# Two sum layers and an attention layer on a graph: who stores the line of scores, when its broadcast is issued, and where three waits stand

## The chip, the cores and the metric

The kernel runs on one core of a Trainium2 chip. The metric is the device time of one execution in microseconds (us). The engines of a core run their own instruction streams and meet at semaphores: TensorE (PE, with its weight loads as PEld), VectorE (DVE), ScalarE (ACT), GpSimd (POOL) and SyncE (SP), which here only issues DMAs. A small "q" behind an engine's name in a row marks an instruction that its sequencer handles, such as the issue of a DMA.

## The reference, cut to what matters

The graph has 6250 nodes with 128 features, and 106250 edges (50000 drawn pairs in both directions and a loop for every node), each with 32 features of its own.

```python
# block 1: three layers of sums
for l in range(3):
    m = concatenate([x[src], x[dst], edge_attr], axis=1) @ Wm[l].T + bm[l]
    x = leaky_relu(segment_sum(m, dst), 0.01)
x = leaky_relu(x, 0.01)
x = layernorm(x0 + x)
# block 2: attention
h = x @ W;  a_src = h @ att_src;  a_dst = h @ att_dst
e = leaky_relu(a_src[src] + a_dst[dst], 0.2)
alpha = softmax of e over the edges of each dst
out = segment_sum(alpha[:, None] * h[src], dst) + bias
x = layernorm(x + out)
```

## The kernel before

Nodes stand in 49 blocks (`NB`) of 128 rows (`P`). A sum over the edges of a node is a product with a matrix of counts, `counts`, in DRAM: how often node i is a source of node j. For a few of the edges (the ones that have a place of their own) the rows of the source nodes are gathered by indirect DMA and summed by a product with one-hots. Numbers are held as two 16-bit parts, high and low ("halves"), whose sum is precise.

The columns of the result are worked off in quads: `NQA` = 13 quads of up to four blocks in each layer, `Q` counting through two layers (`NQ2` = 26) and `q` within one; the last quad has two blocks. The counts of a quad are read in `PC` = 7 pieces (`read(Q, c)`, SyncE, L1205: 128 x 3 x 896, 672 KB), each multiplied by TensorE at L1634.

The program is a row of blocks, one after the other; a block ends when every engine has come to its end. The stages of this execution:

- up to 549: the counts are built and sum layer 0 is computed.
- the block with `l == 1`, 549 to 1219, holds sum layers 1 (549 to 858) and 2 (to 1207). In each quad: dense products (L1634), then gathered edge rows (GpSimd L1064) and their product (TensorE L1612); ScalarE copies the sums (L1134/L1135); TensorE multiplies by the weights (L1557 to L1559); ScalarE copies y (L1145); VectorE makes the layer's output (L1350, L1364); TensorE transposes it (L1567). In layer 2 follow the residual addition and layernorm (VectorE L1369 to L1383, ScalarE's square root L1159), x1 and its store (L1162), h and `hrow` (ScalarE L1164), the store of `table_h` (L1115, helper `keep_h`), the two dot products with the attention vectors (VectorE L1394/L1397), the exponentials (ScalarE L1101/L1102) and the weighted rows in two halves: high by ScalarE (L1107), low by VectorE (`weigh_low`, L1467), stored by SyncE (`keep_weighted`, L1219) for the gathers of the attention.
- two blocks of the kind `l != 1` and others of which nothing is taken (to 1225).
- the attention block, 1225 to 1702. Its units are (quad, piece, 3 or 4 of the 7 blocks), 14 to a quad (`NM`). For a unit ScalarE computes the steps from the row of `a_dst` (L2240), VectorE masks them with the counts (L2076) and makes the rest (L2079), and TensorE multiplies (L2191). GpSimd gathers the rows of the single edges (L2027).
- two more blocks of which the short way is taken, without work, to the end of the span.

The first four attention pieces are loaded at the end of the `l == 1` block (L1243), the rest from L2007.

Names of the change. The *row table* `ztab[1]` (`rows_hi_lo` in rows) holds the halves of layer 1's input; SyncE stores it in seven parts at the start of the block (L1226), and GpSimd's first gather of layer 1 waits for all. The *line* is `a_dst` of all nodes, written in two parts from ScalarE's copies of a transposed tile (`keep_line`, L1122: 47 and 2 blocks) to DRAM by SyncE (L1248, L1256), and read back into all partitions as the *row* (`row`, which lies in `feat`) by broadcasts (L1250, L1251, L1258). Unit 0 of the attention needs three blocks of it (`row_in`), the second quad all (`rest_in`).

`resid` is the residual's tile of layer 2. ScalarE loads it (L1143, in the last quad SyncE, L1239). Both the x1 store and the `table_h` store count on one semaphore, so that the load waits for both:

```python
if k == 2 and q:
    exponentials(q - 1)
if k == 2 and q < NQA - 1:
    if q:
        act.wait_ge(last_stored, 32 * q)
    act.dma_start(resid[:, a:z, :], ...).then_inc(res_got, 16)
act.wait_ge(y_ps, Q + 1)
nc.scalar.copy(feat[:, at], bank[3][:, w]).then_inc(lin, 1)
```

What sets the order is the order of the code on each engine; DMAs of one engine go out in the order of its instructions.

## Time and profile before

| | |
|---|---|
| median of 3 runs | 1706.32 us (1705.52 to 1709.78) |
| profiled execution | 1709.55 us |
| its span | 1707.8 us |
| mean granted TensorE clock | 0.94 of full speed |
| TensorE busy | 1484.0 us, 87% (weight loads 1112.6 us, 65%) |
| VectorE busy | 1167.0 us, 68% |
| ScalarE busy | 848.5 us, 50% |
| GpSimd busy | 1075.2 us, 63% |
| DMA | 386.66 MB, 226 GB/s in the mean |

The span is the stretch that the records cover; the time of the execution is a little longer. The busy shares are means over stages with different limits, so a change in one stage has to be read from that stage: the stretches, waits and single instructions below are of the profiled execution, in us from the start of its span.

### The profile page before, as it was taken

What the parts mean: (1) busy time and instruction counts of PE and PEld (TensorE: products, weight loads), DVE (VectorE), ACT (ScalarE), POOL (GpSimd) and SP (SyncE); (2) the same over time, 40 slices, a digit from 0 to 9 for tenths busy, and PEclk for the clock granted to TensorE, in tenths of its full rate; (3) what the DMA queues carried; (4) which work ended last, traced back from release to release, by engine and by line L of the source; (5) the groups of instructions that cost most, each with busy time, mean ns of one, the idle gap of its engine ahead of it and who ended that gap; (6) DMA issues with size and microseconds to landing.
All of it is one profiled execution on the core that took longest, in us unless ns stands there. A gap on an engine that the chain in (4) does not pass through costs nothing. (4 is left out here: it accounts for less than half of the span.)

```text
span 1707.8 us, 30399 instructions
## 1 busy us (share of the span) xinstructions
PE 1484.0 (87%) x11517; PEld 1112.6 (65%) x11517; DVE 1167.0 (68%) x2471; ACT 848.5 (50%) x1748; POOL 1075.2 (63%) x970
## 2 busy tenths in 40 slices
PE   5388888988897899999898999997299999999995
PEld 4266777767675455555555555555188888888884
DVE  7799999999996411111112545545489999999996
ACT  3356666666665200000001222223488888888885
POOL 6378887888882377777737777673255566555650
PEclk9789999999898899999998999998599999999998
DMA  5356767766665989888687999994666676766661
GB/s 159 110 204 214 260 234 244 255 232 211 247 230 190 353 261 287 263 275 265 194 264 217 293 299 282 287 274 118 210 210 202 206 226 216 211 200 200 211 195 44
DMA packets 209448, 386.66 MB, mean 226 GB/s; under 512 B 22117, under 2 KB 179891, under 8 KB 204172
## 3 DMA queue, kind: packets, MB, share of 16 engines
q1 hardware_dynamic: 137280, 258.29, 46.1%
q0 software_dynamic: 39584, 107.06, 20.4%
q10 hardware_dynamic: 32428, 19.24, 3.7%
q8 instruction: 95, 1.56, 0.4%
q14 instruction: 61, 0.50, 0.1%
HBM read 299.21 MB, written 85.29 MB: 225 GB/s over the span
## 5 line engine op out<-in xcount | busy, mean ns | idle before, releaser
L1064 POOL DMA_INDIRECT shared<-rows_hi_lo,edge_pairs x432 | 429.5, 994 | 219.9 <-issue 118.6
L2191 PE MATMUL bank<-weighted,shared 128*128 128x258 f16 x2352 | 394.0, 274 | 0.0
L2191 PE MATMUL wide<-weighted,shared 128*128 128x258 f16 x1274 | 335.2, 274 | 35.0 <-DVE shared L2076 30.3
L2027 POOL DMA_INDIRECT acc<-weighted_rows,edge_pairs x188 | 220.0, 1170 | 205.3 <-issue 104.3
L2240 ACT ACTIVATE att_steps<-feat,steep_src 128x384 bf16<-128x384 f32 (+1 forms) x637 | 326.3, 590 | 37.9 <-DVE shared L2076 37.4
L904 ACT CAST count_stage<-wide 128x784 f16<-128x784 f32 x296 | 238.5, 812 | 149.1 <-PE wide L829 145.0
L868 PE MATMUL bank<-zs,count_stage 128*128 128x256 f16 x1813 | 250.7, 281 | 0.3 <-PE bank L846 0.3
L2191 PEld LDWEIGHTS bank<-weighted,shared 128*128 128x128 f16 x2352 | 229.9, 98 | 30.5
L829 PE MATMUL wide<-shared 128*128 128x196 f16 x1184 | 161.6, 264 | 66.6 <-DVE shared L738 65.3
L868 PEld LDWEIGHTS bank<-zs,count_stage 128*128 128x128 f16 x1813 | 180.1, 100 | 26.1 <-issue 0.5
L1634 PE MATMUL wide<-l_piece,weighted 128*128 128x384 f16 (+1 forms) x1092 | 185.2, 324 | 8.4 <-DMA l_piece<-counts 5.4
L1634 PE MATMUL wide<-l_piece,acc 128*128 128x384 f16 (+1 forms) x1092 | 186.8, 325 | 0.0
L688 POOL DMA_INDIRECT shared<-rows_hi_lo,edge_pairs x120 | 149.9, 1249 | 36.6 <-issue 35.1
L829 PEld LDWEIGHTS wide<-shared 128*128 128x128 f16 x1184 | 109.4, 103 | 96.1 <-DVE shared L738 88.6
L2191 PEld LDWEIGHTS wide<-weighted,shared 128*128 128x128 f16 x1274 | 123.0, 98 | 59.1 <-DVE shared L2076 33.0
L2076 DVE TENSOR_TENSOR shared<-shared,att_steps 128x1536 f16<-128x1536 f16 (+3 forms) x182 | 148.3, 815 | 15.6 <-PE bank L2191 12.5
L2079 DVE TENSOR_TENSOR shared<-shared 128x1536 f16<-128x1536 f16 (+3 forms) x182 | 149.8, 823 | 6.3
L1634 PEld LDWEIGHTS wide<-l_piece,weighted 128*128 128x128 f16 x1092 | 103.4, 100 | 77.8 <-issue 13.7
L1634 PEld LDWEIGHTS wide<-l_piece,acc 128*128 128x128 f16 x1092 | 104.8, 101 | 70.7 <-issue 15.1
L736 DVE TENSOR_TENSOR shared<-edge_keys,iota_pairs 128x1568 f16<-128x1568 f16 x148 | 143.2, 967 | 0.0
L738 DVE TENSOR_TENSOR shared<-edge_keys,iota_pairs 128x1024 f16<-128x1024 f16 x148 | 101.1, 683 | 0.0
L1145 ACT COPY feat<-wide 128x512 f32<-128x512 f32 (+2 forms) x26 | 14.6, 560 | 168.4 <-PE wide L1559 116.1
(300 smaller groups left out, 2078.4 us busy)
## 6 DMA issues: line engine op xcount, KB each, us to landing
l_piece<-counts SPq DMA_DIRECT2D x144, 672.0 KB, 5.4
shared<-counts SPq DMA_DIRECT2D x108, 672.0 KB, 4.4
counts<-count_stage SPq DMA_DIRECT2D x37, 1568.0 KB
shared<-rows_hi_lo,edge_pairs POOLq DMA_INDIRECT x552
weighted_rows<-weighted SPq DMA_DIRECT2D x11, 518.0 KB, 8.3
rows_hi_lo<-zs SPq DMA_DIRECT2D x7, 448.0 KB
rows_hi_lo<-weighted SPq DMA_DIRECT2D x7, 448.0 KB
acc<-weighted_rows,edge_pairs POOLq DMA_INDIRECT x188, 3.7
```

The source lines that it names most:

```text
L688: pool.indirect_dma_start(edge_row(g, t), None, ztab[0], bass.IndirectOffsetOnAxis(ap=gpairs[:, LG[g], t, 0:1].bitcast(U32), axis=0)).then ...
L736: nc.vector.tensor_tensor(cols[:, v, :, :, :], key[:, 0, :, :].unsqueeze(2).to_broadcast([P, BG // 2, CW, 2]), iota2[:].unsqueeze(1).to_br ...
L829: mm = nc.tensor.matmul(wide[n % 2][:, g * 256:g * 256 + CW], lows[:, b % NV, m // 2, :, m % 2], cols[:, b % NV, m // 2, :, m % 2], start= ...
L868: mm = nc.tensor.matmul(got[:, 0:2 * D], stage[:, d % NS, b * P:(b + 1) * P], zs[:, b, :, :].rearrange("p k f -> p (k f)"), start=(b == 0) ...
L904: nc.scalar.copy(to[:, u, :, :, :], wide[u % 2][:].rearrange("p (g n) -> p g n", g=UG)[:, :, 0:CW].rearrange("p g (b w) -> p g b w", w=GW) ...
L1064: pool.indirect_dma_start(rows16[:, t, :], None, ztab[k], bass.IndirectOffsetOnAxis(ap=gpairs[:, j, t, 0:1].bitcast(U32), axis=0)).then_in ...
L1634: mm = nc.tensor.matmul(bank[v][:, d0 * P:z * P], halves[k][:, b, part, :], piece_of(c)[:, 0:z - d0, h * P:(h + 1) * P], start=(b == 0 and ...
L2027: pool.indirect_dma_start(edge_row(i).bitcast(I32), None, wtab, bass.IndirectOffsetOnAxis(ap=gpairs[:, j, t, 0:1].bitcast(U32), axis=0)).t ...
L2076: nc.vector.tensor_tensor(pos, p_in, steps[:, s % NV, 0:n, 0:hn, :].rearrange("p s b n -> p s (b n)"), ALU.min).then_inc(pos_ready, 1)
L2079: nc.vector.tensor_tensor(masks[:, s % NV, 1, 0:n, 0:hn, :].rearrange("p s b n -> p s (b n)"), p_in, pos, ALU.subtract).then_inc(rest_read ...
L2191: mm = nc.tensor.matmul(bank[2 * (d + 1) + kind][:, 0:2 * HE], masks[:, s % NV, kind, d, h, :], wh[:, b, kind * 2 * HE:(kind + 1) * 2 * HE ...
L2240: st = nc.scalar.activation(steps[:, s % NV, 0:n, h, :], row_q, ACT.Relu, bias=steep_src[:, b:b + 1], scale=STEEP)
```

## The change

1. *Row table.* SyncE stores parts 0 to 3, each ahead of one of the second quad's piece reads, and ScalarE stores parts 4 to 6 after its small store of L1091 (`keep_rows`). GpSimd waits for both queues.
2. *Residual and `table_h`.* ScalarE loads the residual in every quad of layer 2 directly behind its copy of the sums, and waits for the x1 stores alone. The `table_h` stores count on a semaphore of their own (`h_stored`), awaited before `hrow` is written again.
3. *The line.* ScalarE stores both parts itself, each after its copy. In the `l == 1` block SyncE issues only the broadcast of the first three blocks. The rest of the row (46 blocks, in one broadcast) and the last two quads' table stores are issued by SyncE at the start of the attention block, ahead of its piece reads.
4. *`weigh_low`* of the last two quads is done by VectorE at the start of the attention block; TensorE waits for it in the last piece of the first quad.
5. ScalarE's first load of the attention's residual stands behind its first three steps instead of ahead of them, and waits for `h_stored`.
6. The wait for the output's stores stands in the last block instead of at the end of the attention block.

The core of the diff (helpers that only moved up in the file, `quad_blocks` and `scaled_rows`, are left out):

```diff
+        SP_STORES = 4
+
+        def keep_rows(eng, c, stored):
+
+            eng.wait_ge(lo_ready, c + 1)
+            eng.dma_start(ztab[1][c * PH * P:(c + 1) * PH * P, :].rearrange("(k p) f -> p k f", p=P),
+                          halves[1][:, c * PH:(c + 1) * PH, :, :].rearrange("p k h f -> p k (h f)")).then_inc(stored, 16)
+
+        def weigh_low(dve, q):
+
+            blocks = quad_blocks(q)
+            for kind in range(2):
+                dve.wait_ge(high_ready, 2 * q + kind + 1)
+                nc.vector.tensor_tensor(half(blocks.start, blocks.stop, kind, 1),
+                                        scaled_rows(q, kind).rearrange("p (k f) -> p k f", f=D),
+                                        half(blocks.start, blocks.stop, kind, 0), ALU.subtract).then_inc(low_ready, 1)
+
+        def keep_weighted(sp, q):
+
+            blocks = quad_blocks(q)
+            sp.wait_ge(low_ready, 2 * q + 2)
+            sp.dma_start(wtab[blocks.start * P:blocks.stop * P, :].rearrange("(k p) f -> p k f", p=P),
+                         wh_bits[:, blocks, :]).then_inc(table_out, 16)
...
-                                pool.wait_ge(ztab_out, 16 * (2 * PC + (NQA if k == 2 else 0)))
+                                pool.wait_ge(ztab_out, 16 * (PC + SP_STORES + (NQA if k == 2 else 0)))
+                                pool.wait_ge(line_out, 16 * (PC - SP_STORES))
...
+                            for c in range(SP_STORES, PC):
+                                keep_rows(act, c, line_out)
...
-                                              hrow[:, a:z, :]).then_inc(last_stored, 16)
+                                              hrow[:, a:z, :]).then_inc(h_stored, 16)
...
-                                n = a_lines[part].shape[0]
+                                b, n = part * B_END, a_lines[part].shape[0]
                                 act.wait_ge(across, part + 1)
                                 nc.scalar.copy(a_lines[part], bank[1][0:n, part * P:(part + 1) * P]).then_inc(line_ready, 1)
+                                act.wait_ge(line_ready, part + 1)
+                                act.dma_start(line_dram[b:b + n, :], a_lines[part]).then_inc(rest_in if part else line_out, 16)
...
+                                if k == 2:
+                                    if q:
+                                        act.wait_ge(last_stored, 16 * q)
+                                    act.dma_start(resid[:, a:z, :], x[rows, :].rearrange("(k p) f -> p k f", p=P)).then_inc(res_got, 16)
                                 if k == 2 and q == NQA - 1:
                                     keep_h(q - 1)
                                 if k == 2 and q:
                                     exponentials(q - 1)
-                                if k == 2 and q < NQA - 1:
-                                    if q:
-                                        act.wait_ge(last_stored, 32 * q)
-                                    act.dma_start(resid[:, a:z, :], x[rows, :].rearrange("(k p) f -> p k f", p=P)).then_inc(res_got, 16)
...
                                 act.wait_ge(h_ps, q + 1)
+                                if q:
+                                    act.wait_ge(h_stored, 16 * q)
                                 nc.scalar.copy(hrow[:, a:z, 0:D], bank[6][:, w].rearrange("p (k f) -> p k f", f=D)).then_inc(h_ready, 1)
...
-                                sp.wait_ge(lo_ready, c + 1)
-                                sp.dma_start(ztab[1][c * PH * P:(c + 1) * PH * P, :].rearrange("(k p) f -> p k f", p=P),
-                                             halves[1][:, c * PH:(c + 1) * PH, :, :].rearrange("p k h f -> p k (h f)")).then_inc(ztab_out, 16)
+                                if c < SP_STORES:
+                                    keep_rows(sp, c, ztab_out)
+                                if c:
+                                    read(1, c - 1)
+                            read(1, PC - 1)
                             for Q in range(1, NQ2):
                                 for c in range(PC):
-                                    read(Q, c)
+                                    if Q > 1:
+                                        read(Q, c)
                                     if c == 4 and 0 <= Q - 2 < NQA:
                                         keep_halves(Q - 2)
                                 if Q - 3 >= NQA:
-                                    keep_weighted(Q - 3 - NQA)
-                            keep_weighted(NQA - 3)
-                            a, z, _, _ = of_quad(NQA - 1)
-                            end = quad_blocks(NQA - 1)
-                            sp.wait_ge(last_stored, 32 * (NQA - 1))
-                            sp.dma_start(resid[:, a:z, :], x[end.start * P:end.stop * P, :].rearrange("(k p) f -> p k f", p=P)).then_inc(res_got, 16)
...
-                            line_all = line_dram.rearrange("(a b) p -> a (b p)", a=1)
-                            sp.wait_ge(line_ready, 1)
+                            sp.wait_ge(line_out, 16 * (PC - SP_STORES + 1))
                             sp.wait_ge(y_done, NQA - 1)
-                            sp.dma_start(line_dram[0:B_END, :], a_lines[0]).then_inc(line_out, 16)
-                            sp.wait_ge(line_out, 16)
                             sp.dma_start(row[:, 0:ND * P], line_all[:, 0:ND * P].partition_broadcast(P)).then_inc(row_in, 16)
-                            sp.dma_start(row[:, ND * P:B_END * P], line_all[:, ND * P:B_END * P].partition_broadcast(P)).then_inc(rest_in, 16)
-                            keep_weighted(NQA - 2)
-                            keep_weighted(NQA - 1)
-                            sp.wait_ge(line_ready, 2)
-                            sp.wait_ge(y_done, NQA)
-                            sp.dma_start(line_dram[B_END:NB, :], a_lines[1]).then_inc(line_out, 16)
-                            sp.wait_ge(line_out, 32)
-                            sp.dma_start(row[:, B_END * P:NP], line_all[:, B_END * P:NP].partition_broadcast(P)).then_inc(rest_in, 16)
...
-                            weigh_low(NQA - 2)
                             guard()
                             weigh_high(NQA - 1)
-                            weigh_low(NQA - 1)
...
+                    keep_weighted(sp, NQA - 2)
+                    keep_weighted(sp, NQA - 1)
+                    sp.wait_ge(rest_in, 16)
+                    sp.dma_start(row[:, ND * P:NP], line_all[:, ND * P:NP].partition_broadcast(P)).then_inc(rest_in, 16)
                     for g in range(NS, NQA * PC):
                         read(g)
...
+                    weigh_low(dve, NQA - 2)
+                    weigh_low(dve, NQA - 1)
...
+                            if q == 0 and c == PC - 1 and k == 0 and kind == 0:
+                                pe.wait_ge(low_ready, 2 * NQA)
...
-                    load(0)
                     act.wait_ge(row_in, 16)
                     for m in range(NV):
                         make_step(0, m)
+                    act.wait_ge(h_stored, 16 * NQA)
+                    load(0)
                     act.wait_ge(neg_ready, 1)
                     nc.scalar.activation(f[:], z[:], ACT.Exp).then_inc(f_ready, 1)
...
-                    act.wait_ge(out_stored, 16 * (NQA + 1))
                 with act.Else():
-                    act.sem_inc(s_tick, 1)
+                    with act.If(way(act)):
+                        act.wait_ge(h_stored, 16 * NQA)
...
-                    act.sem_inc(s_tick, 1)
+                    act.wait_ge(stored, 16 * (NQA + 1))
```

Three places in the order of the instructions. First, SyncE at the start of the `l == 1` block, before (`l_piece` and `shared` are the slots of the count pieces, `rows_hi_lo` is the row table):

```order
L1205 DMA l_piece<-counts 128x3x896 x6
L1205 DMA shared<-counts 128x3x896
L1226 DMA rows_hi_lo<-weighted 128x7x256 x7
L1205 DMA l_piece<-counts 128x3x896 x6
L1205 DMA shared<-counts 128x3x896
L1205 DMA l_piece<-counts 128x3x896 x5
```

and now:

```order
L1239 DMA l_piece<-counts 128x3x896 x6
L1239 DMA shared<-counts 128x3x896
L1003 DMA rows_hi_lo<-weighted 128x7x256 x2
L1239 DMA l_piece<-counts 128x3x896
L1003 DMA rows_hi_lo<-weighted 128x7x256
L1239 DMA l_piece<-counts 128x3x896
L1003 DMA rows_hi_lo<-weighted 128x7x256
L1239 DMA l_piece<-counts 128x3x896 x4
L1239 DMA shared<-counts 128x3x896
L1239 DMA l_piece<-counts 128x3x896 x5
```

The stores stood behind seven reads and ahead of the next seven; now two stand together, the others between reads, and three are gone from this queue.

Second, SyncE at the end of the `l == 1` block, before (`weighted_rows` is the table of the weighted rows, `a_dst_line` the line, `feat` the row):

```order
L1219 DMA weighted_rows<-weighted 128x4x259 x2
L1239 DMA shared<-in_x 128x2x128
L1243 DMA shared<-counts 128x3x896 x4
L1248 DMA a_dst_line<-dst 47x128
L1250 DMA feat<-a_dst_line 128x384
L1251 DMA feat<-a_dst_line 128x5632
L1219 DMA weighted_rows<-weighted 128x4x259
L1219 DMA weighted_rows<-weighted 128x2x259
L1256 DMA a_dst_line<-dst 2x128
L1258 DMA feat<-a_dst_line 128x256
```

and now:

```order
L1019 DMA weighted_rows<-weighted 128x4x259 x2
L1269 DMA shared<-counts 128x3x896 x4
L1273 DMA feat<-a_dst_line 128x384
L1229 UNCONDITIONAL_BRANCH
L1274 UNCONDITIONAL_BRANCH
```

and, in the attention block:

```order
L2006 COMPARE_AND_BRANCH
L1019 DMA weighted_rows<-weighted 128x4x259
L1019 DMA weighted_rows<-weighted 128x2x259
L2016 DMA feat<-a_dst_line 128x5888
L2011 DMA shared<-counts 128x3x896 x80
```

Two table stores and one broadcast moved behind the blocks' border, ahead of the attention's 80 reads; the line's stores and the residual's load are gone.

Third, ScalarE in the last quad of layer 2, before (`table_h` is stored from `l_hrow`; `dst` 47x128 is the line's first part):

```order
L1134 ACTIVATE dst<-bank,unit 128x128
L1135 ACTIVATE dst<-wide,unit 128x128
L1115 DMA table_h<-l_hrow 128x4x132
L1101 ACT_TABLE_LOAD
L1101 ACTIVATE l_e_q<-l_e_argument 128x4
L1102 ACTIVATE l_e_q<-l_e_argument 128x4
L1145 COPY feat<-wide 128x256
L1122 COPY dst<-wide 47x128
L1159 ACT_TABLE_LOAD
```

and now:

```order
L1165 ACTIVATE dst<-bank,unit 128x128
L1166 ACTIVATE dst<-wide,unit 128x128
L1170 DMA shared<-in_x 128x2x128
L1144 DMA table_h<-l_hrow 128x4x132
L1130 ACT_TABLE_LOAD
L1130 ACTIVATE l_e_q<-l_e_argument 128x4
L1131 ACTIVATE l_e_q<-l_e_argument 128x4
L1176 COPY feat<-wide 128x256
L1151 COPY dst<-wide 47x128
L1153 DMA a_dst_line<-dst 47x128
L1190 ACT_TABLE_LOAD
```

The residual's load stands ahead of the `table_h` store and the exponentials (in the other quads too, ahead of the exponentials), and the store of the line stands behind its copy.

## Rows read from the trace of the kernel before

**Rows 1.** Windows: stretch, us, PE PEld DVE ACT POOL busy, clock, DMA share, GB/s.

```profile
1206.80:1230.00 23.20, 0.00 (x0) 0.00 (x0) 2.73 (x11) 4.49 (x8) 3.33 (x4) 0.50 0.54 189
1230.00:1690.00 460.00, 452.16 (x4050) 392.72 (x4051) 429.82 (x849) 402.01 (x915) 249.55 (x213) 0.99 0.65 199
```

**Rows 2.** Waits of all engines, whole span: us in total, times, longest.

```profile
ACT feat L1145 <- DMA table_h<-l_hrow: 52.4, 9, 7.0
...
PE bank L1567 <- DVE shared L1364: 6.1, 8, 1.5
...
SPq L1258 <- DMA a_dst_line<-dst: 10.6, 1, 10.6
```

**Rows 3.** Waits: GpSimd 604 to 856, TensorE 604 to 859, GpSimd 940 to 1180.

```profile
POOL shared L1064 <- PE bank L1612: 2.4, 8, 0.3
...
PE bank L1612 <- DMA shared<-rows_hi_lo,edge_pairs: 21.9, 15, 4.3
...
POOL shared L1064 <- PE bank L1612: 19.8, 26, 3.3
```

**Rows 4.** Last store in the timeline; drains (count, ns, start) at two blocks' ends.

```profile
1699.64 0.54 ACTq L2304 DMA_DIRECT2D out<-att_nodes  x1
...
L1921 ACTq DRAIN  x1: 8/8/8, 1702.3 to 1702.3; - x1
...
L2312 DVEq DRAIN  x1: 54/54/54, 1706.2 to 1706.2; - x1
```

**Rows 5.** Timeline, end of the sum block: start, us, engine, line, operation [idle before].

```profile
1192.38 0.26 ACT L1122 COPY dst<-wide 47x128 f32<-47x128 f32 x1
...
1193.46 0.69 PE L1567 MATMUL bank<-ident,shared 128*128 128x128 f32 x2 [1.40 <-DVE shared L1364]
...
1195.32 0.42 DVE L1369 TENSOR_TENSOR shared<-shared,bank 128x256 f32<-128x256 f32 x1 [1.91 <-DMA shared<-in_x]
...
1203.02 1.29 DVE L1467 TENSOR_TENSOR weighted<-shared,weighted 128x512 f16<-128x512 f32 x2
...
1218.77 0.34 SPq L1258 DMA_DIRECT2D feat<-a_dst_line  x1
```

**Rows 6.** Drains at the ends of the blocks of L1000, from 1200 to 1226.

```profile
L1000 ACTq DRAIN  x2: 8/44/81, 1206.8 to 1222.1; - x2
...
L1000 SPq DRAIN  x2: 7/7/7, 1219.3 to 1222.2; - x2
```

**Rows 7.** Timeline, start of the attention block and its ninth unit.

```profile
1225.07 0.40 ACTq L2231 DMA_DIRECT2D att_resid<-x_rows  x1
...
1229.03 0.96 DVE L2076 TENSOR_TENSOR shared<-shared,att_steps 128x1536 f16<-128x1536 f16 x1 [2.49 <-ACT att_steps L2240]
...
1246.56 0.96 DVE L2076 TENSOR_TENSOR shared<-shared,att_steps 128x1536 f16<-128x1536 f16 x1 [0.60 <-PE bank L2191]
```

**Rows 8.** DMA issues: count, KB each, median us from issue to landing.

```profile
shared<-counts SPq DMA_DIRECT2D x108, 672.0 KB, 4.4
...
feat<-a_dst_line SPq DMA_DIRECT2D x1, 2816.0 KB, 11.1
```

**Rows 9.** Timeline, ScalarE in one quad of layer 2.

```profile
1040.33 0.38 ACTq L1115 DMA_DIRECT2D table_h<-l_hrow  x1
...
1050.24 0.58 ACT L1145 COPY feat<-wide 128x512 f32<-128x512 f32 x1 [6.98 <-DMA table_h<-l_hrow]
```

**Rows 10.** Timeline, start of layer 1: GpSimd and TensorE.

```profile
575.06 0.94 POOL L1064 DMA_INDIRECT shared<-rows_hi_lo,edge_pairs  x1 [49.62 <-DMA rows_hi_lo<-weighted]
...
578.77 4.40 PE L1634 MATMUL wide<-l_piece,weighted 128*128 128x384 f16 x14 [5.42 <-DMA l_piece<-counts]
...
600.58 0.94 POOL L1064 DMA_INDIRECT shared<-rows_hi_lo,edge_pairs  x1 [3.33 <-PE bank L1612]
```

**Rows 11.** Windows at the start of layer 1.

```profile
563.20:574.20 11.00, 10.15 (x64) 6.33 (x61) 7.69 (x9) 2.35 (x4) 0.00 (x0) 1.00 1.07 318
574.20:588.70 14.50, 9.93 (x40) 4.83 (x41) 1.54 (x8) 0.67 (x2) 10.37 (x11) 0.76 1.03 357
```

42 lines of the change are left out of this document (17 added, 25 removed).

## The prediction

> **What bounds the kernel now.** First the table of stages [rows 1]. From 1230 to 1690 TensorE is busy 452 of 460 us, so whatever moves the start of that stretch moves the end of the kernel by as much. Just ahead of it, from 1206.8 to 1230, TensorE does nothing. Then the waits [rows 2]: in the two sum layers TensorE waits 6.1 us for VectorE's L1364, and ScalarE waits 52.4 us at its copy of y (L1145) for the store of `table_h`.
>
> Who bounds layer 1? Between 604 and 856 the longest gap that TensorE causes on GpSimd is 0.3 us, the gap that stands between any two gathers, while TensorE waits 21.9 us for gathers [rows 3]. So GpSimd's chain of 216 gathers bounds it. In layer 2 it is the reverse: from 940 to 1180 GpSimd waits 19.8 us for TensorE, up to 3.3 us at a time, so TensorE bounds it and what it saves there counts.
>
> **The change part by part.** The sum is made against the profiled execution's span of 1707.8 us.
>
> *Last wait moved.* ScalarE issues the last store at 1699.64 for 0.54 us, that is until 1700.18, and leaves the block only at 1702.3. Then come two more blocks without work: VectorE reaches the end of the first at 1706.2 [rows 4], and the span ends at 1707.8. After the change ScalarE leaves at 1700.2, and its wait stands in the last block, entered some 4 us later, when the store (2.1 us from issue to landing here) has long landed. Everything behind moves up: **-2.0 us**. Nothing is queued behind the new wait but the end of the program. The bounds are -2.1 and 0 (were the end held by something other than ScalarE).
>
> *End of the sum block.* Now SyncE ends it: its second piece of the a_dst line is stored behind table stores and a 2816 KB broadcast, SyncE waits 10.6 us for it [rows 2] and issues the last broadcast at 1218.77 [rows 5]. SyncE is out at 1219.3, ScalarE was at 1206.8 [rows 6]. After: ScalarE stores both pieces, and SyncE's last step is the short broadcast of three blocks. The line's first part is copied at about 1192.5 and stored right after; even if it took the 10.6 us of the other piece, SyncE would be out by 1204. So ScalarE or VectorE ends the block. Their chain gets shorter too. In the last quad VectorE waits 1.91 us for the residual that SyncE loaded, and starts its addition at 1195.32; TensorE's rows for it were ready at 1193.46 + 0.69 = 1194.15 [rows 5]. ScalarE now loads that residual some 4 us earlier, so the chain starts about 1.0 us sooner. Block end 1206.8 - 1.0 = 1205.8 instead of 1219.3: -13.5. The empty blocks from 1219.3 to 1225.07 stay as they are.
>
> In the attention block ScalarE no longer issues the load of L2231 (0.40 us) ahead of its steps. VectorE gets the four subtractions of the last two quads between its z and its first mask: 1.29 us for a quad of four blocks [rows 5], half of that for one of two, 1.9 us together. VectorE stood idle 2.49 us there [rows 7], so they are covered with 0.6 us to spare (0.2 after ScalarE's steps come 0.4 sooner). I take -0.2 for this place; with the cover gone they would cost 1.9. Sum **-13.7 us**; bounds -11.6 (no shorter chain, the cover partly gone) and -14.0.
>
> *What now queues in the attention block.* SyncE starts with two table stores (6 blocks of 128 rows of 1036 bytes, 777 KB) and the broadcast of 46 blocks (3008 KB), and only then asks for the fifth piece (672 KB): 4457 KB in one queue. The broadcast of before took 11.1 us for 2816 KB [rows 8], 254 KB/us. At that rate, from about 1228 in the old time, the fifth piece lands at 1245.6; VectorE takes it at 1246.56 [rows 7] and is some units ahead of TensorE, which would stall only about 3 us later. GpSimd's gathers now wait for these table stores, some us past the old start; TensorE needs them a quad later. ScalarE needs the rest of the row for the second quad only. So **0**, with 1 us to spare before VectorE idles and about 4 before TensorE does.
>
> *Layer 2.* ScalarE today waits for the store of `table_h`, issued at 1040.33, before it loads the residual, and only then copies y: 6.98 us of wait at 1050.24 [rows 9]. The lateness goes through VectorE (L1350, L1364) to TensorE's transpose L1567, which waits up to 1.5 us for it at a time. After the change the store is awaited a quad later, before `hrow` is written again, and the load waits for the x1 store alone. TensorE's waits of this kind sum to 6.1 us in 8 places [rows 2]; the 1.40 us at 1193.46 [rows 5] belong to a chain with no such store in it, which leaves **-4.7 us**; bounds 0 and -6.1. GpSimd has room for it, 19.8 us [rows 3].
>
> *Start of layer 1.* SyncE stores seven parts of the row table behind seven loads and then asks for the second quad's pieces, so TensorE stands 5.42 us at 578.77 [rows 10] and restarts below full speed (granted clock 0.76 in the mean of that stretch, between its levels of 1.2 and 2.4 GHz [rows 11]). But layer 1 is GpSimd's. It starts at 575.06, when the stores have landed, and loses 3.03 us at 600.58 (3.33 less the usual 0.30), as TensorE had not yet freed the first slots. That loss goes, since TensorE reaches its edge sums some 5 us sooner: -3.0. Against it: the transfers already run at 318 to 357 GB/s over these stretches [rows 11], and two loads of 672 KB now stand ahead of the fourth store in SyncE's queue. 1.38 MB at 357 GB/s is 3.9 us by which the gathers start later. Sum **+0.9 us**. TensorE then waits longer, but its 21.9 us of waits [rows 3] absorb that. Bounds: -3.0 (the stores come in no later) and +6.7 (ScalarE's three stores end behind three more loads, 5.8 us). I take +0.9: with the transfers saturated, a new order of the same bytes moves some up and others down.
>
> The Trainium skill (DMA: Bandwidth & Descriptors, section Issuing engines are not separate DMA queues) says that transfers issued from several engines run on the same 16 DMA engines and interleave, and that starting them from several engines saves only issue time. By that rule the second queue brings the stores in no sooner and +0.9 stands; without it they might come in no later, and this term would be -3.0. No stretch of this trace has both queues full of such stores.
>
> Sum: -2.0 - 13.7 + 0 - 4.7 + 0.9 = **-19.5 us**, a span of 1688.3. The profiled execution took 1709.55, 3.2 us above the median of the runs (1706.32); from the median I predict 1706.3 - 19.5 = **1686.8 us**.
>
> **The rivals.**
> 1. *The second queue helps* (start of layer 1 at -3.0): 1682.9. For it: stretches with stores run at 318 GB/s where loads reach 357, a gap that two queues might fill. Against: the gap is small. Chance 0.15. If TensorE, not GpSimd, were the bound, at least its 5.4 us would come: 1680.5; [rows 3] speak against it. Chance 0.04.
> 2. *The gathers start much later* (+6.7): 1692.6. For it: ScalarE's stores are issued last of all. Chance 0.12.
> 3. *Layer 2 gives nothing*, since the residual's load stands behind the `table_h` store in the same queue and VectorE waits for it instead: 1691.5. For it: that store, issued at 1040.33, was awaited until 1050.24 [rows 9]. Against: the load starts when the store ends, as now, and is issued ahead of time. Chance 0.13.
> 4. *The block's end does not come free*: the `table_h` store of the quad before is now awaited ahead of the last `hrow` copy, while 2.7 MB of attention pieces load beside it, asked for 5 us earlier than now. If half of the 13.7 is lost: 1693.7. Chance 0.06.
> 5. *Slower than before*: the fifth piece comes so late that TensorE stands in the first attention quad (L2191, ninth unit). Each us past 1249.5 costs one. To use up 19.5 us and 5 more it must land past 1274, which is 4457 KB in 46 us, under 97 KB/us, where 254 was measured: 1712. Chance 0.02.
>
> **How the numbers follow.** The forecast has 0.48. The cases reach from 1680.5 to 1693.7; leaving out the two ends and case 5, I take 1681 to 1692.5. A difference of 0.3%, 5.1 us, is about what a measurement of this kernel can tell from no change. Only case 5, or several losses together, come near it: faster 0.95, same 0.03, slower 0.02.
>
> **What the changed profile would show.** Right: the stretch without TensorE work ahead of attention shrinks from 23 to about 10 us; SyncE leaves the sum block before ScalarE; in layer 2 ScalarE's copy of y waits for TensorE and not for a store, and L1567 waits only in the last quad; the first gather starts near 579 with no 3 us gap after the first 18; TensorE does not wait for counts in quad 1, but longer for gathers at its end; from the last store to the end it is 5.6 instead of 7.6 us. Wrong: a wait for a piece in the ninth attention unit, a first gather past 582, or a late ScalarE at the block's end because the line or `hrow` waited.

## The result: 13 us faster, where 19.5 was predicted

Before 1707.30 us (median of 4, 1705.52 to 1709.78), changed 1694.03 us (median of 4, 1692.74 to 1700.78). The ratio is 0.9923, 95% interval 0.9901 to 0.9945: 13.3 us less. A second set of runs on another chip gave the same ratio, 0.9923 (0.9902 to 0.9943). The forecast was 1686.8 and the range ended at 1692.5; the median lies 1.5 us above it. The forecast started from a median of before of 1706.32, of three runs; with the fourth run it is 1707.30, so 1.0 of the 7.2 us between forecast and result is the starting point, and 6.2 are the change.

The profiled execution of the changed kernel was the slowest of its four (1700.78 us, span 1699.0). It is 8.8 us below the profiled one of before, though everything that the change touches had gained 16.2 us by then. The first row shows where the rest is: VectorE begins the `l == 1` block at 556.83, and at 549.46 before (its same instruction, L1277). Layer 0, whose code is not touched, took 7.4 us more. So from here on each stage is measured from its own start. The instruction in the kernel before:

```profile
549.46 0.20 DVE L1277 TENSOR_REDUCE unit<-row_norms 128x1 f32<-128x49 f32 x1 [5.60 <-PEq L1696]
```

The timeline of the changed kernel at the start of layer 1 (start, us, engine, line, operation, idle before), to be held against [rows 10]:

```profile
556.83 0.20 DVE L1292 TENSOR_REDUCE unit<-row_norms 128x1 f32<-128x49 f32 x1 [5.56 <-PEq L1700]
...
562.04 5.71 SPq L1003 DMA_DIRECT2D rows_hi_lo<-weighted  x2
...
571.86 4.98 ACTq L1003 DMA_DIRECT2D rows_hi_lo<-weighted  x3
...
574.24 1.93 SPq L1003 DMA_DIRECT2D rows_hi_lo<-weighted  x1
...
577.48 2.44 PE L1638 MATMUL wide<-shared,weighted 128*128 128x384 f16 x14
...
588.00 0.94 POOL L1091 DMA_INDIRECT shared<-rows_hi_lo,edge_pairs  x1 [56.87 <-DMA rows_hi_lo<-weighted]
...
610.48 0.94 POOL L1091 DMA_INDIRECT shared<-rows_hi_lo,edge_pairs  x1 [0.30 <-issue]
```

The last of the seven stores is issued by 576.8 (574.24 and 571.86 plus their issue), and the first gather starts at 588.0, 31.2 us into the block; before it was 575.06 - 549.46 = 25.6. SyncE's fourth store, issued at 574.24, lands 11.7 us later, 29.1 us into the block; ScalarE's three are the last in, some 2 us behind it at most, as the first gather starts then. TensorE no longer waits for counts in the second quad, and the 3.33 us gap behind GpSimd's first 18 gathers is 0.30.

The waits of the changed kernel, whole span, to be held against [rows 2]: the wait for the store of `table_h` is gone from ScalarE's copy of y (L1176 now), which waits for TensorE instead, and the one of the transpose (L1571 now) has shrunk from 6.1 us to 2.3.

```profile
ACT feat L1176 <- PE wide L1563: 147.3, 25, 9.2
...
PE bank L1571 <- DVE shared L1379: 2.3, 2, 1.4
```

The ends of the blocks (drains, with which an engine leaves a block: count, ns, first and last start; then the timeline), to be held against [rows 4, 6, 7]. L1036 is the block that L1000 was:

```profile
L1036 SPq DRAIN  x2: 7/7/7, 1206.5 to 1215.0; - x2
...
L1036 ACTq DRAIN  x2: 80/80/81, 1211.9 to 1215.3; - x2
...
1221.47 0.96 DVE L2086 TENSOR_TENSOR shared<-shared,att_steps 128x1536 f16<-128x1536 f16 x1 [0.19 <-ACT att_steps L2252]
...
1692.74 0.54 ACTq L2317 DMA_DIRECT2D out<-att_nodes  x1
```

SyncE leaves the sum block 5.4 us ahead of ScalarE, and the attention's first mask waits 0.19 us where it waited 2.49: the four moved subtractions are covered, with that much to spare. The last store is issued at 1692.74 and the span ends at 1699.0.

The table of stages around the border and in the attention, to be held against [rows 1]: from the last product of the sum block, inside the first stretch (x4), to the first of the attention at 1222.48 TensorE stands 13.3 us, where by the same measure it stood 26.3 (1203.74 to 1230.05), and in the attention it is busy as before.

```profile
1206.80:1222.50 15.70, 0.97 (x4) 0.18 (x5) 8.03 (x38) 7.25 (x15) 0.00 (x0) 0.50 0.21 64
1222.50:1685.00 462.50, 454.70 (x4067) 394.73 (x4068) 431.33 (x855) 404.01 (x921) 254.49 (x216) 0.99 0.66 206
```

### The profile page after: what moved, and what is told of

It is laid out like the page before. It is cut to its first block and busy times, and to the rows that moved or that the text cites. A ratio compares the mean times of both kernels' runs of the same rounds, so it can differ in the third digit from the quotient of the medians.

```text
span 1699.0 us, 30410 instructions
## 1 busy us (share of the span) xinstructions
PE 1493.3 (88%) x11517; PEld 1119.3 (66%) x11517; DVE 1166.7 (69%) x2471; ACT 849.2 (50%) x1748; POOL 1085.3 (64%) x970
## 5 line engine op out<-in xcount | busy, mean ns | idle before, releaser
L1091 POOL DMA_INDIRECT shared<-rows_hi_lo,edge_pairs x432 | 433.4, 1003 | 218.2 <-issue 120.1
L2203 PE MATMUL bank<-weighted,shared 128*128 128x258 f16 x2352 | 394.7, 274 | 0.0
L2203 PE MATMUL wide<-weighted,shared 128*128 128x258 f16 x1274 | 335.6, 274 | 22.0 <-DVE shared L2086 17.3
L868 PE MATMUL bank<-zs,count_stage 128*128 128x256 f16 x1813 | 254.6, 284 | 0.3 <-PE bank L846 0.3
L2203 PEld LDWEIGHTS bank<-weighted,shared 128*128 128x128 f16 x2352 | 230.1, 98 | 30.7
L688 POOL DMA_INDIRECT shared<-rows_hi_lo,edge_pairs x120 | 151.5, 1262 | 36.6 <-issue 35.4
L2086 DVE TENSOR_TENSOR shared<-shared,att_steps 128x1536 f16<-128x1536 f16 (+3 forms) x182 | 148.3, 815 | 14.1 <-PE bank L2203 13.3
L2203 PEld LDWEIGHTS wide<-weighted,shared 128*128 128x128 f16 x1274 | 123.1, 98 | 46.2 <-DVE shared L2086 20.0
L1638 PEld LDWEIGHTS wide<-l_piece,weighted 128*128 128x128 f16 x1092 | 104.2, 100 | 72.5 <-issue 13.3
L1328 DVE TENSOR_TENSOR shared<-edge_local,iota_pairs 128x2560 f16<-128x2560 f16 x24 | 35.7, 1488 | 96.4 <-PE bank L1616 96.3
```

The costliest lines, as they stand in the source:

```text
L688: pool.indirect_dma_start(edge_row(g, t), None, ztab[0], bass.IndirectOffsetOnAxis(ap=gpairs[:, LG[g], t, 0:1].bitcast(U32), axis=0)).then ...
L868: mm = nc.tensor.matmul(got[:, 0:2 * D], stage[:, d % NS, b * P:(b + 1) * P], zs[:, b, :, :].rearrange("p k f -> p (k f)"), start=(b == 0) ...
L1091: pool.indirect_dma_start(rows16[:, t, :], None, ztab[k], bass.IndirectOffsetOnAxis(ap=gpairs[:, j, t, 0:1].bitcast(U32), axis=0)).then_in ...
L1638: mm = nc.tensor.matmul(bank[v][:, d0 * P:z * P], halves[k][:, b, part, :], piece_of(c)[:, 0:z - d0, h * P:(h + 1) * P], start=(b == 0 and ...
L2086: nc.vector.tensor_tensor(pos, p_in, steps[:, s % NV, 0:n, 0:hn, :].rearrange("p s b n -> p s (b n)"), ALU.min).then_inc(pos_ready, 1)
L2203: mm = nc.tensor.matmul(bank[2 * (d + 1) + kind][:, 0:2 * HE], masks[:, s % NV, kind, d, h, :], wh[:, b, kind * 2 * HE:(kind + 1) * 2 * HE ...
```

## The experiments

### More profiles of the two kernels

One profile of each is too few here, so each kernel was profiled four more times, in three further sets of runs; the fourth and fifth profiles of both come from one chip.

> The changed kernel once more, for a second profile. In the first one three quads of layer 2 ran at a granted clock of 0.93 and took 26.15 us instead of 24.45; the kernel with the residual's part alone had none. If the falls belong to the changed kernel's code they stand in the same quads again; if they belong to the phase of one execution (its layer 0 ended at 556.8, others at 549 to 559) they stand elsewhere or are gone, and layer 2 is then up to 5 us shorter than in the first profile. First gather of layer 1 some 31 us after the block's start, again.

> The kernel before once more, for a second profile. Its first profile has layer 0 over at 549.5 us and 1158.3 us from there to the end; all eight other profiles so far, of kernels that do not touch layer 0, have it over at 550 to 560 (six of them at 555 to 560). If the first profile was an unusual execution (theory F: the pair of profiles compared unequal executions, and the single terms are right only on the average), layer 0 ends here at 555 or later, the rest takes 1150 us rather than 1158, and layer 2 (from the last transposed quad of layer 1 to that of layer 2) takes under 300 us rather than 302.1. If the first was typical (theory G: the change itself costs some us in layer 0), all three are as they were, within 1 us.

> A third profile of the kernel before, with the same expectations as the second: theory F says that layer 0, layer 1 and layer 2 each differ between executions by 3 us or more, theory G that they agree with the first profile within 1 us.

> The changed kernel, third profile. Layer 2 took 300.4 us in the first (three quads at a clock of 0.93) and 295.4 in the second (none). Theory F: again a value between 295 and 301, in steps of 1.7 us, one for each quad with a fall; first gather at 31 to 32 us after the block's start in all three.

> Fourth profile of the kernel before. By chance (H): layer 0 ends anywhere from 547 to 560 us, at least one of the two further profiles of before at 555 or later, as in five of the eight profiles of other kernels. Systematic (S): 547 to 553 again. Rest from the block's start to the end 1156 to 1158 us; layer 2 in 301 to 305.

> Fourth profile of the changed kernel. H: layer 0 ends anywhere from 547 to 560. S: 555 to 558, with 551 as the exception. Rest 1136 to 1143 us, first gather at 31 to 32 us, layer 2 in 295 to 301.

> Fifth profile of the kernel before. As for the fourth: layer 0 over at 547 to 553 us (S) or anywhere from 547 to 560 (H); the rest 1156 to 1158 us.

> Fifth profile of the changed kernel. As for the fourth: layer 0 over at 555 to 558 us (S) or anywhere from 547 to 560 (H); the rest 1136 to 1143 us.

The table has us from the start of the block's first VectorE instruction (L1277 before, L1292 after). The first gather and "layer 1" are both counted from there. "Layer 1" ends with TensorE's first transposed block (L1567, L1571) of layer 2's first quad, "layer 2" with the first transposed block of its last quad, "border" is from there to the attention's first product (L2191, L2203), "attention" ends where its last product starts, "tail" is the rest of the span.

```
            layer 0  first gather  layer 1  layer 2  border  attention  tail   span
before       549.5      25.6        341.9    302.1    36.6     464.6    13.2  1707.8
before_2     553.1      25.5        340.0    301.8    35.8     465.1    13.2  1709.0
before_3     547.3      25.8        339.6    305.1    35.7     464.7    13.3  1705.7
before_4     552.6      25.3        338.4    301.4    35.5     464.8    13.4  1706.1
before_5     551.8      25.6        339.3    301.8    36.0     464.7    13.2  1706.8
mean         550.9      25.6        339.9    302.4    35.9     464.8    13.2  1707.1
after        556.8      31.2        342.8    300.4    22.5     465.2    11.2  1699.0
after_again  557.5      31.8        343.0    295.4    22.4     464.3    11.4  1694.0
after_3      550.8      31.5        345.3    299.0    22.4     464.9    11.2  1693.5
after_4      556.0      31.3        343.2    295.8    22.4     464.5    11.5  1693.5
after_5      555.8      31.0        342.8    297.0    22.4     465.2    11.2  1694.4
mean         555.4      31.3        343.4    297.5    22.4     464.8    11.3  1694.8
difference    +4.5      +5.8        +3.6     -4.9    -13.5      +0.1    -1.9   -12.2
predicted      0        +3.9        +0.9     -4.7    -13.7       0      -2.0   -19.5
```

Theories F and G both missed for layer 0 of the kernel before: F wanted it at 555 or later, G within 1 us of the first profile, and it came at 553.1 and 547.3. Chance (H) missed too: it wanted at least one of its last two profiles at 555 or later, and they came at 552.6 and 551.8.

Two things come out of the table. First, the touched stages sum to -16.8 us, and layer 0 takes 4.5 us of that back. Second, layer 2 takes 295.4 to 300.4 us in one and the same kernel. The table by stage shows why. These are steady quads of layer 2 in the first profile of the changed kernel (stretch, us, busy times, then granted clock, DMA share and GB/s):

```profile
976.60:1001.00 24.40, 23.46 (x157) 14.33 (x157) 12.85 (x51) 6.80 (x12) 18.89 (x19) 1.00 0.97 301
1001.00:1027.20 26.20, 25.16 (x158) 14.92 (x158) 12.96 (x52) 6.80 (x12) 18.55 (x19) 0.93 0.92 281
1027.20:1051.70 24.50, 23.46 (x158) 14.36 (x158) 12.95 (x52) 6.80 (x12) 18.99 (x19) 1.00 0.97 302
```

and this is where the time of the middle one goes, its first instructions on TensorE:

```profile
1001.05 1.10 PE L1561 MATMUL wide<-dst,w 128*128 128x512 f32 x2 [0.98 <-issue]
...
1003.13 2.02 PE L1563 MATMUL wide<-shared,w 128*128 128x512 f32 x2
```

The granted clock from 2.2 us after the pause on:

```profile
1003.30:1006.50 3.20, 3.20 (x7) 1.19 (x8) 0.18 (x1) 1.31 (x3) 2.57 (x3) 0.50 1.10 375
```

In the second profile of the changed kernel the same place reads:

```profile
1003.99 1.13 PE L1563 MATMUL wide<-shared,w 128*128 128x512 f32 x2
```

The same two products take 2.02 us or 1.13 us: the granted clock fell from 2.4 to 1.2 GHz for a short while, some 2 us after the end of a pause of 1.0 us, and the quad took 1.7 us more. Of the nine steady quads of layer 2 this happened to 3, 0, 2, 0 and 1 in the five profiles of the changed kernel and to 0, 2, 2, 1 and 1 in those of before: six each. Nothing here ties it to the change; it is noise of 1.7 us a piece.

Whether layer 0's 4.5 us belong to the change is not decided by this table: the two kernels hardly overlap (547 to 553, 551 to 557), which speaks for the expectation called S, but nothing of the change stands ahead of the end of layer 0. The medians hint that it is no accident of these profiles: 13.3 and 13.7 us in the two sets of runs leave about 3 of the 16.8 us unaccounted for as well. But that is an estimate, within the intervals of these medians, and those runs have no stages.

### One part alone, and its opposite

The residual's part alone, in the kernel before (beside these lines the `table_h` stores count on `h_stored`, and SyncE's load in the last quad is gone):

```diff
+                                if k == 2:
+                                    if q:
+                                        act.wait_ge(last_stored, 16 * q)
+                                    act.dma_start(resid[:, a:z, :], x[rows, :].rearrange("(k p) f -> p k f", p=P)).then_inc(res_got, 16)
                                 if k == 2 and q == NQA - 1:
                                     keep_h(q - 1)
                                 if k == 2 and q:
                                     exponentials(q - 1)
-                                if k == 2 and q < NQA - 1:
...
```

> The kernel before with the residual's part of the change alone (residual loaded right behind the sums copy, table_h stores on a semaphore of their own, no residual load by SyncE in the last quad). In the changed kernel's profile the first steady quads of layer 2 take 24.45 us each, but every third one takes 26.15, with the granted clock at 0.93 in it, where all quads of before stood at 1.00. Theory A (the waits that went were replaced by falls of the clock): this kernel shows the same: TensorE waits some 2.3 us for VectorE's transposed input in layer 2 instead of 6.1, one to three quads of some 26.1 us at a clock near 0.93, and layer 2 (from the copy of y of the first quad of layer 2's predecessor to that of the last quad) shorter by 1 to 3 us only. Rival B (the falls come from the other parts, which shift layer 2 in time, or belong to that one execution): all quads 24.45 us at clock 1.00 and layer 2 shorter by 4.7 to 6 us. Time of the whole: 0 to 6 us below before.

Measured: 1703.76 us against 1713.55, ratio 0.9943 (0.9921 to 0.9965). Layer 2 takes 296.7 us, 5.7 less than the mean of before, with all steady quads at 24.4 to 24.5 us and a clock of 1.00. Theory A, that falls of the clock stand in for the waits removed, is not borne out: one profile without a fall says little, but the ten above have as many falls with the waits as without. The border to the attention is 31.5 us where before it is 35.9. Its SyncE no longer loads the last residual, for which it had waited 13.5 us for `table_h` in the kernel before; so some 4 us of the border's gain can be had with this part alone.

And the changed kernel without it:

```diff
+                                if k == 2:
+                                    if q:
+                                        act.wait_ge(last_stored, 16 * q)
+                                        act.wait_ge(h_stored, 16 * q)
+                                    act.dma_start(resid[:, a:z, :], x[rows, :].rearrange("(k p) f -> p k f", p=P)).then_inc(res_got, 16)
```

(behind the exponentials)

> The changed kernel with the residual's load put back behind the exponentials and waiting for the table_h store too. Theory A: the waits of TensorE for the transposed input are back (some 6 us in 8 places), the quads take 24.5 to 26.3 us at a clock of 1.00, and layer 2 is longer than in the changed kernel by 1 to 3 us. Rival B: layer 2 longer by what the waits sum to, and the falls of the clock stay where they are.

Measured: 1707.65 us, ratio 0.9961 (0.9938 to 0.9983). The waits are back: ScalarE waits 61.3 us for `table_h` at its copy of y, TensorE 5.3 us at its transpose. Layer 2 takes 310.5 us, 13 more than in the changed kernel and 8 more than before. That is more than this part is worth; most of the difference stands in the last quad, where ScalarE now waits itself for the `table_h` store that SyncE used to wait for:

```profile
1209.13 0.39 ACTq L1175 DMA_DIRECT2D shared<-in_x  x1
1209.56 0.37 ACT L1177 COPY feat<-wide 128x256 f32<-128x256 f32 x1 [6.02 <-DMA table_h<-l_hrow]
```

The last wait alone:

```diff
-                    act.wait_ge(out_stored, 16 * (NQA + 1))
...
-                    act.sem_inc(s_tick, 1)
+                    act.wait_ge(stored, 16 * (NQA + 1))
```

> The kernel before with the last wait's part of the change alone (ScalarE awaits the output's stores in the last block). From the last store to the end 1.9 us less than before, 6.2 instead of 8.1, as in every profile of the changed kernel; everything else equal, so 1.9 us in all, 0.1%, which the times alone can't show. Layer 0: if its longer time comes with the changed parts of the block behind it, it is over at 547 to 553 us as before; if it comes with any change of the program, at 554 to 560.

Measured: 1710.28 us, ratio 0.9995 (0.9977 to 1.0013), which the times can't tell from no change, as expected. The profile can: the tail takes 11.5 us instead of 13.2. And its layer 0 ended at 555.2, above all five of before, though this kernel differs from before in its very last wait only. So a long layer 0 occurs without any part of the change in the `l == 1` block. The expectation that all else stays equal did not hold: layer 1 took 336.2 us, 2.2 less than the shortest of before, with the same code.

### The row table

The same changed kernel with three other orders of the seven stores. SyncE's four ahead of all loads (ScalarE's three as changed):

```diff
+                            for c in range(SP_STORES):
+                                keep_rows(sp, c, ztab_out)
                             for c in range(PC):
-                                if c < SP_STORES:
-                                    keep_rows(sp, c, ztab_out)
-                                if c:
-                                    read(1, c - 1)
-                            read(1, PC - 1)
+                                read(1, c)
```

> The changed kernel, but SyncE issues its four stores of the row table ahead of all of the second quad's loads (ScalarE still stores the other three). Theory D (the stores land late since loads go ahead of them in the queue): the first gather starts 25 to 26 us after the block's start as before, not 31; TensorE stands again for the second quad's counts, GpSimd loses some 3 us after its first 18 gathers, and layer 1 ends some 2.6 us earlier than in the changed kernel. Rival E (the store of the last parts by ScalarE behind its own work is what is late): the first gather stays at 29 to 31 us.

All seven by SyncE, each ahead of a load:

```diff
-                                if c < SP_STORES:
-                                    keep_rows(sp, c, ztab_out)
+                                keep_rows(sp, c, ztab_out if c < SP_STORES else line_out)
...
-                            for c in range(SP_STORES, PC):
-                                keep_rows(act, c, line_out)
```

> The changed kernel with all seven stores issued by SyncE, each ahead of one of the second quad's loads (six loads ahead of the last store). Theory D: the last stores come behind still more loads, first gather at 31 us or later, up to 34. Rival E: 28 us or earlier, since nothing waits for ScalarE.

All seven by SyncE ahead of all loads, as before the change (`SP_STORES = 7` and the edit of the first):

> The changed kernel with the row table stored as before: all seven parts by SyncE ahead of the second quad's loads. Everything else as changed. Theory D: first gather at 25 to 26 us, GpSimd's loss of 3 us is back, layer 1 ends 2 to 3 us earlier than in the changed kernel, the same as first4. If the second queue helps the stores, first4 has its first gather earlier than this one by 1 us or more.

The first gather in the three, in this order (SyncE's four first, seven interleaved, seven first); their blocks start at 554.6, 559.8 and 551.7:

```profile
585.45 0.94 POOL L1091 DMA_INDIRECT shared<-rows_hi_lo,edge_pairs  x1 [54.84 <-DMA rows_hi_lo<-weighted]
```

```profile
595.17 0.94 POOL L1091 DMA_INDIRECT shared<-rows_hi_lo,edge_pairs  x1 [59.40 <-DMA rows_hi_lo<-weighted]
```

```profile
577.32 0.95 POOL L1091 DMA_INDIRECT shared<-rows_hi_lo,edge_pairs  x1 [50.00 <-DMA rows_hi_lo<-weighted]
```

That is 30.8, 35.4 and 25.6 us into the block; layer 1 takes 340.5, 349.2 and 339.6. The times are 1694.35, 1699.85 and 1691.33 us against 1709.92 (ratios 0.9903, 0.9932 and 0.9901; the changed kernel in the same set 1696.26). Theory D, that loads ahead in the same queue make the stores late, holds for the interleaved order in one queue, which is the latest, but it is not enough: with SyncE's stores all ahead of its loads the gathers begin only some 0.5 us earlier, where it expected 25 to 26 us. Theory E holds there in so far as ScalarE's three are late, but not because they stand behind its own work. In the first of these kernels they are issued from 569.65 on, 15.0 us into the block, beside seven loads that SyncE issues from 571.57 on, and are in at 585; with all seven in one queue ahead of the loads, the last three are issued later, from 568.80 on or 17.1 us into the block, and are in by 577.3. From 571.6 to 585.4 the DMA engines of the first kernel are full (a busy share of 1.08, 360 GB/s). A store in the other queue does not run past the loads here; it shares the engines with them.

Layer 1 follows the order: in the eleven profiles with the order of before, variants counted in, it takes 336.2 to 341.9 us, in the seven with the changed order 342.8 to 345.3. One thing stays open: with SyncE's four first it took 340.5, though its gathers began at 30.8. Its 216 gathers took 275.3 us from the first start to the last, against 277.9 in the third of these kernels; there is one profile of each.

### TensorE's pause in each quad

The pause of 1.0 us ahead of the linear step was taken for TensorE's wait for ScalarE's copy of the sums, though the profile names "issue" for all of them but one; the edit below bears it out, as the pauses go with it. One of the step's three products needs no sums; here it goes first. In the kernel before and in the changed one:

```diff
+                                nc.tensor.matmul(bank[3][:, w], w0e[:, k, :], eaT[:, at], start=True, stop=False)
                                 pe.wait_ge(taken, Q + 1)
                                 pe.wait_ge(xd_ready, Q + 1)
-                                if Q:
-                                    pe.wait_ge(y_ready, Q)
-                                nc.tensor.matmul(bank[3][:, w], w0[:, k, 0, :], sums[Q % 2][:, w], start=True, stop=False)
-                                nc.tensor.matmul(bank[3][:, w], w0e[:, k, :], eaT[:, at], start=False, stop=False)
+                                nc.tensor.matmul(bank[3][:, w], w0[:, k, 0, :], sums[Q % 2][:, w], start=False, stop=False)
```

(with the wait for `y_ready` ahead of the first line)

> The kernel before with one reordering on TensorE: of the three products of the linear step the one that needs no sums (the edge features' part, some 1.1 us at full clock) is issued first and the wait for ScalarE's sums copy stands behind it. In the profile of before TensorE stands 1.0 us ahead of this step in each quad of layer 2. Theory A (the clock falls behind such a pause): the pause goes, no quad of layer 2 falls below 1.00 except at the ends, and layer 2 gets shorter by some 1.0 us in each of 11 quads, 8 to 11 us in all. Rival C (layer 2 is held by the transfers, whose busy share is 0.93 to 0.99, or by GpSimd's gathers, 18 of 1.25 us in a quad, 22.5 us): the time goes into waits for gathered rows instead and layer 2 gains under 4 us.

> A second profile of the kernel before with the product that needs no sums first in TensorE's linear step. In its first profile layer 0 was over at 555.9 us. If that was chance: 547 to 553 now. If layer 0 takes longer in any program other than the one before: 554 to 560 again. Layer 2 again near 304.6 us with waits for the transposed input in place of the pauses.

> The changed kernel with the same reordering on TensorE. Theory A: no pause of 1.0 us, no fall of the clock in the steady quads, quads of 23.4 us: layer 2 shorter than in the changed kernel by 11 x 1.0 plus 3 x 1.7, together 13 to 16 us. If the falls do not hang on the pause: 8 to 11 us, with quads of 23.4 and 25.1. Rival C: under 5 us, with waits for gathers in its place.

In the kernel before it brings nothing that can be told: 1710.38 us, ratio 0.9979 (0.9947 to 1.0012), layer 2 304.6 and 301.2 us. The pauses are gone, and this has taken their place:

```profile
ACT feat L1145 <- DMA table_h<-l_hrow: 55.1, 9, 8.1
...
PE bank L1567 <- DVE shared L1364: 19.9, 10, 3.8
```

ScalarE's copy of y still waits for the store, so TensorE only comes sooner to where it waits for it. (The second profile has 15.4 us in place of the 19.9.) The clock fell in three and in four of the nine steady quads as well. Neither theory A nor rival C had foreseen these waits. In the changed kernel, where that wait is gone, the same edit takes layer 2 to 288.4 us, 9.1 below the mean, all steady quads at a clock of 1.00, and the whole to 1684.09 us (ratio 0.9831, 0.9789 to 0.9873). That lies in the range of the case without gain from the clock (8 to 11), but some 2 of the 9.1 us are falls that this profile lacks and the mean has (6 of 1.7 us in five profiles); against the profile of the changed kernel without a fall (295.4) it is 7.0. What TensorE now waits for in layer 2 are above all gathered rows, 10.6 us. Layer 0 of the second profile of this edit in the kernel before ended at 559.4.

The two variants that gained, together:

> The changed kernel with the row table stored as before (all seven parts by SyncE ahead of the second quad's loads) and with the product that needs no sums first in TensorE's linear step: the two variants that gained, together. If they add: layer 1 ends 2 to 3 us earlier than in the changed kernel, layer 2 takes 282 us instead of 295 to 300, and the whole is 12 to 15 us below the changed kernel, 26 to 28 below the kernel before. If GpSimd's gathers bound layer 2 once TensorE's pauses are gone, the earlier start of layer 1 is still kept.

Measured: 1679.69 us (1677.96 to 1683.78) against 1711.98, ratio 0.9817 (0.9778 to 0.9857), the fastest of all. Layer 1 takes 339.7 us and layer 2 284.0: both gains are kept, and this version beats both kernels. The 32 us below the kernel before are more than the 26 to 28 expected; in its profile layer 2 is 18.4 below the mean of before and the border 13.5.

## Why the prediction missed

- *Last wait*: -2.0 predicted, -1.9 in the mean of five profiles, -1.7 in the kernel with that part alone. Right.
- *End of the sum block*: -13.7 predicted, -13.5 found. SyncE is out first and ScalarE and VectorE end the block, as foreseen; the moved subtractions are covered, with the 0.2 us to spare that were reckoned once ScalarE's steps come sooner. The residual's part can have a larger share in it than the 1.0 us I gave it: alone it gives 4.4.
- *Attention's queue*: 0 predicted, +0.1 found. Rival 5 did not come up. A slip in the working did no harm: 46 blocks of the row are 2944 KB, not 3008, which brings the fifth piece 0.3 us sooner in that reckoning.
- *Layer 2*: -4.7 predicted, -4.9 found, though the first profile alone showed -1.7. Most of what lay between was three falls of the clock, 5 us in all, which come in both kernels alike. Rival 3 (nothing gained) is out: the part alone gives -5.7.
- *Start of layer 1*: this term was mis-sized. +0.9 was taken as -3.0 for the lost gap and +3.9 for two loads ahead of SyncE's fourth store. The gap went, but GpSimd's 216 gathers took only 2.3 us less from first to last (276.4 us where it was 278.7, means of five), and they began 5.8 us later, not 3.9: +3.6 in all. For SyncE's stores the working was right: the fourth landed 29.1 us into the block, 3.5 us past the first gather of before. But it took ScalarE's as no later than these. The runs showed the reverse: ScalarE's stores, which share the transfers' engines with SyncE's loads, come in last, and hold the gathers at 30.8 us even where SyncE's four are ahead of all loads. This was the mechanism of rival 2, at about half its size. The sign set for it, a first gather past 582, did not come: counted from the block's start of before, the gathers begin at 580.8. The Trainium skill (DMA: Bandwidth & Descriptors, section Issuing engines are not separate DMA queues) says that DMAs started by different engines run on the same 16 DMA engines and interleave. The traces agree, as the second queue brought the stores in no sooner: the two-queue order began 5.2 us later (30.8) than the one-queue order (25.6).
- *The sum against the median*: the step "from the median I predict 1706.3 - 19.5" took every stage that the change doesn't touch as equal. Layer 0 wasn't: 4.5 us longer in the mean of five. With +2.7 for the start of layer 1 this is nearly all of the 7.3 us between predicted and profiled difference (19.5 and 12.2). What lengthens layer 0 stays open. It differs by 6 us between executions of one program; in 15 profiles of programs other than before it ended at 550 to 560 and in five of before at 547 to 553; a program with only its last wait moved had 555.2, and the kernel before with the product moved in the linear step 555.9 and 559.4. So no part of the change is needed for it, but whether it hangs on the program at all or on chance, these runs can't say.

## What to carry to other kernels

Splitting a batch of stores over a second queue didn't speed them up here, where loads filled the transfer engines; it gave up the one thing that order in a queue bought, that no load ran beside the stores that everybody waited for (first gather at 30.8 us instead of 25.6). Removing a pause on the bounding engine paid only once the next wait behind it was gone: the same edit gave nothing that can be told in the kernel before and 7 to 9 us in the changed one. And compare stages from their own start in several profiles before trusting a sum to a few us: here an untouched stage differed by more than most of the terms.

## What the runs showed of the hardware

The granted clock of TensorE fell for a moment in layer 2, in quads that were otherwise the same (pauses of 1.0 us, 23.5 us of work), and from one execution of one kernel to the next in other quads or in none; each fall cost 1.7 us. With the pauses filled, none of the nine steady quads showed one in either of the two changed variants; in the kernel before, where the same edit left longer waits at the transpose, three and four did. With 12 falls in the 90 steady quads of the table's ten profiles, none in 18 can still be chance. Layer 0's time, 547 to 560 us over all profiles, was the other surprise; in the pair of profiles compared, the first of before and the second of the changed kernel, most of the 8.0 us had come by 217 us, and between 106 and 217 VectorE waited for gathered edge features for 7.6 us in the one and 14.8 us in the other.
